# A graph network on one Trainium2 core: the transposes of running maxima one slot later, with half the descriptor scratch

## The chip, the core and the metric

The kernel runs on one core of one Trainium2 chip. The metric is device time in microseconds (us), the median of several executions. TensorE, the matrix engine, is PE in the profile (its weight loads are PEld); VectorE is DVE, ScalarE is ACT, GpSimd is POOL and SyncE is SP.

## The reference

Two graph layers over 3125 nodes with 128 features and 100000 edges that are sorted by destination:

```python
# layer 1: maximum over the messages of a node's edges
msgs = z[edge_dst] @ Wd + z[edge_src] @ Ws + edge_weight[:, None] * ww[None, :] + bm
agg = jax.ops.segment_max(msgs, edge_dst, num_segments=n)
agg = jnp.where(deg[:, None] > 0, agg, 0)
x = _layernorm(x + relu(z @ W1a + agg @ W1b + b1) @ W2 + b2)
# layer 2: two rounds of: mean over the neighbours, two matrices
mean = segment_sum(h[src], dst) / jnp.maximum(deg, 1.0)[:, None]
h = mean @ Wl.T + bl + h @ Wr.T           # relu after the first round
x = _layernorm(x + h)
```

## The kernel before

A first stage transforms the node rows once (the term with Ws) and stores them in HBM as the table zs_d. Then comes the edge loop. The edges are cut into 391 superbatches of 256, and two superbatches make a group: NG = 196 groups (the last has one superbatch). The edge loop does two things at once: it finds the largest message of each destination node, and it builds in SBUF the dense matrix adj of how many edges run from node to node, which layer 2 multiplies with.

For each group g the work passes through these steps.

- GpSimd gathers the source rows of the group's edges from zs_d, 128 rows at a time, four indirect DMAs for one group (`gathers`, L755), into a ring gring that holds GR = 4 groups. Before group g it waits until group g - 4 has been taken out of the ring.
- TensorE adds the edge weight's term (L1263) and transposes the gathered rows (L1266) into one of two PSUM banks (`rows_T`).
- VectorE runs a scan along the edges that keeps a running maximum and starts anew at each destination (`scan`, L921). The result goes to S, of which there are two entries; the scan of g starts from the last column of g - 1.
- VectorE makes 0/1 matrices by comparing keys (`one_hots`, L901 to L903) and a selector of the last edge of each node (`pick`, L911).
- TensorE transposes the running maxima back (`products`, L1276), and ScalarE copies them to St (`messages`, L636), of which there is one.
- TensorE picks out each node's maximum (L1289) and counts edges (L1292, L1295) (`adjacent`), and ScalarE copies the results into adj and aggT (L628, L629).

The order on each engine is written out by hand in numbered slots k. In slot k TensorE does `rows_T(k)`, `adjacent(k - 2)`, `products(k - 1)`; VectorE does `scan(k)`, then `one_hots(k - 1)` and `pick(k - 1)`; ScalarE does `adjacent(k - 2)`, `messages(k - 1)`. A slot has no fixed length: an engine goes on when its semaphores allow it.

Beside this, each of 25 node tiles of 128 nodes becomes complete somewhere along the loop. `turn(t)` is the slot from which its steps are counted: 3 slots after it TensorE sums degrees (`degrees`, L1308), 5 after it `values` (L1314 to L1316), 7 after it `outputs` (L1321, L1322), 11 `x1_transposed` (L1327), 14 `roots` (L1334); VectorE has `stats` 8 after it, `normed` 10, `three_parts` (L979 to L982) 11; SP stores the result. Pieces of layer 2's first sum over neighbours (`half_piece`, L1340) stand in the list PIECES by slot; the last five are fixed at slots NG - 3 to NG + 1, one a slot, and VectorE adds each to its sum (`add_piece`, L933). After the last group four longer sums follow (`DRAIN`, L1340); they need the parts of finished tiles, which SP loads (L415) once the buffers of the edge loop are free and once the parts of tile 22 are stored (L388). Then come layer 2's dense products and, from 1146 us on, its second sum over neighbours (L1452).

The indirect DMAs of GpSimd use descriptors that are kept in a part of SBUF; its size per partition is an argument of the program, dynamic_dma_scratch_size.

Of the kernel before, what the change touches and what calls it, by code (L numbers as in the profile page):

```python
# [47 lines left out]
def turn(t):  # L48
    return NG + 5 if t == NT - 1 else last_group(t)


def plan():
    made = []
    for p in range(5):
        s = 32 * p + 38
        for q in range(p):
            made.append((s, p, 4 * q, 4 * q + 4, True))
            s += 3
        s = max(s, 32 * p + 49)
        for j in range(p + 1):  # L60
            made.append((s, j, 4 * p, 4 * p + 4, j == 0))
            s += 2
# [6 lines left out]
DRAIN = ((NG + 4, 5, 0, 8), (NG + 8, 5, 8, 16), (NG + 10, 5, 16, LATE), (NG + 12, 6, 0, LATE))  # L69
# [10 lines left out]
def gnn_kernel(nc, x, src, dst, w, Wm, bm, W1, b1, W2, b2, W1lT, b1l, W1rT, W2lT, b2l, W2rT, out):  # L80
# [19 lines left out]
    with ctx:  # L100
# [6 lines left out]
        def carve(base, *shapes):  # L107
# [55 lines left out]
        AREA = 14752  # L163
# [8 lines left out]
            (f32, 2, 512), (f32, 512), (bf16, MR, 512), (f32, 2, 2, 2, W),  # L172
# [114 lines left out]
        SLOTS = NG + 5 + 17  # L287
# [275 lines left out]
        def _(act):  # L563
# [51 lines left out]
            def usual():  # L615
# [15 lines left out]
                def messages(g):  # L631
                    n = edges(g)
                    act.wait_ge(sT_ps, g + 1)
                    if g:
                        act.wait_ge(ae_ps, 2 * g)
                    nc.scalar.copy(St[:, 0:n], S_BANK[:, 0:n]).then_inc(st_sb, 1)  # L636
# [21 lines left out]
                for k in range(SLOTS):  # L658
                    if slots(k, 2) is not None:
                        adjacent(k - 2)  # L660
                    if slots(k, 1) is not None:
                        messages(k - 1)
# [140 lines left out]
        def _(dve):  # L803
# [90 lines left out]
            def usual():  # L894
# [18 lines left out]
                def scan(g):  # L913
# [3 lines left out]
                    if g >= 2:  # L917
                        dve.wait_ge(sT_ps, g - 1)
                    if g:
                        dve.wait_ge(scanned, g)  # L920
                    nc.vector.tensor_tensor_scan(S[:, g % 2, 0:n], mask[:, g % MR, 0:n], T_BANK[g % 2][:, 0:n],  # L921
                                                 S[:, (g + 1) % 2, 511:512] if g else 0.0, ALU.min, ALU.max).then_inc(scanned, 1)
# [61 lines left out]
                for k in range(SLOTS):  # L984
# [5 lines left out]
                    if slots(k, 1) is not None:  # L990
                        one_hots(k - 1)
                        pick(k - 1)
# [10 lines left out]
                    if k == NG + 11:  # L1003
                        add_piece(len(PIECES), 5, True)
                    if k == NG + 16:
# [185 lines left out]
        def _(pe):  # L1191
# [65 lines left out]
            def usual():  # L1257
# [12 lines left out]
                def products(g):  # L1270
# [4 lines left out]
                    for b in range(n // P):  # L1275
                        last = nc.tensor.transpose(S_BANK[:, b * P:(b + 1) * P], S[:, g % 2, b * P:(b + 1) * P], ident[:, :])  # L1276
                    last.then_inc(sT_ps, 1)

                def adjacent(g):
                    pe.wait_ge(st_sb, g + 1)  # L1280
                    pe.wait_ge(picked, g + 1)
                    for s in supers(g):
# [4 lines left out]
                        for u in range(2):  # L1287
                            b = s % 2 * 2 + u
                            nc.tensor.matmul(o[:, 384:384 + W], St[:, b * P:(b + 1) * P], sel[:, g % 2, u, s % 2, :],  # L1289
# [80 lines left out]
                for k in range(SLOTS):  # L1370
# [7 lines left out]
                    if slots(k, 2) is not None:  # L1378
                        adjacent(k - 2)
                    if slots(k, 1) is not None:  # L1380
                        products(k - 1)
# [155 lines left out]
```

## Time and profile before

| | |
|---|---|
| median of 3 runs | 1256.14 us (1254.8 to 1258.58) |
| profiled execution: time / span | 1259.05 us / 1257.2 us |
| busy in the span: PE, DVE, ACT, POOL | 1108.3, 851.6, 366.1, 749.2 us |
| mean granted TensorE clock | 0.811 of full speed |
| indirect DMAs of GpSimd | 782, mean 957 ns |

The span runs from the first to the last instruction; the profiled execution's time also holds what lies around it. Busy times of different engines overlap, so they do not add up to the span.

### The profile page before, as it was taken

How to read it: one execution, taken by the hardware profiler on the slowest of the kernel's cores; microseconds unless marked ns; L12 is line 12 of the kernel's file. 1: busy time of each engine (PE TensorE's matmuls, PEld its weight loads, DVE VectorE, ACT ScalarE, POOL GpSimd, SP SyncE). 2: the span in 40 equal slices, each digit the busy share in tenths (PEclk: the TensorE clock that was granted, in tenths of full speed). 3: DMA queues.
4: the chain of work that ended last, by engine and by line, in shares of the span. 5: the costliest groups of instructions: out<-in, count | busy, mean ns of one | idle time of the engine just before them, and what ended most of it. 6: DMA issues, size and time to landing. Idle time of an engine off the chain costs nothing.

```text
span 1257.2 us, 23186 instructions
## 1 busy us (share of the span) xinstructions
PE 1108.3 (88%) x6917; PEld 809.0 (64%) x6917; DVE 851.6 (68%) x3103; ACT 366.1 (29%) x1182; POOL 749.2 (60%) x789
## 2 busy tenths in 40 slices
PE   4499888998999887988999888999999999868998
PEld 3377766776777666766667766677666765445554
DVE  5366777767776787768777786867767983344444
ACT  2133333333333333333333332333323331121000
POOL 0577777777777777777777777777777750000000
PEclk9656678758776798778886698966969998888999
DMA  5333333334334343344433453333443433431110
GB/s 140 101 81 83 83 94 90 88 84 107 88 91 102 89 106 92 88 99 105 105 87 93 99 120 95 94 87 93 119 108 99 97 77 93 131 110 45 31 33 23
DMA packets 114570, 114.75 MB, mean 91 GB/s; under 512 B 23376, under 2 KB 99623, under 8 KB 114439
## 3 DMA queue, kind: packets, MB, share of 16 engines
q1 hardware_dynamic: 87354, 60.68, 18.6%
q0 software_dynamic: 25024, 51.30, 17.2%
q10 hardware_dynamic: 2061, 1.20, 0.4%
q8 instruction: 60, 0.98, 0.3%
q14 instruction: 71, 0.58, 0.2%
HBM read 100.42 MB, written 12.68 MB: 90 GB/s over the span
## 4 chain that ended last, share of the span: by engine, by line
POOL 47%; PE 26%; issue 17%; DMA 5%; DVE 2%; SPq 1%; ACTq 0%; ACT 0%; POOLq 0%; DVEq 0%
POOL area L755 47%; PE bank L1452 8%; PE bank L1340 3%; PE bank L1289 3%; PE bank L1266 3%; DMA area<-zs_d,area 3%; PE bank L1292 2%; PE bank L1276 2%; PE bank L1263 1%; DMA r_d<-area 1%; PE bank L1430 1%; PE bank L1416 1%; PE bank L1308 1%; DMA adj_w<-in_L_gnn_Wm_dram 1%; DMA area<-x_d 1%
## 5 line engine op out<-in xcount | busy, mean ns | idle before, releaser
L755 POOL DMA_INDIRECT area<-zs_d,area x782 | 748.1, 957 | 276.4 <-issue 233.8
L921 DVE TENSOR_TENSOR_SCAN area<-area,bank 128x512 f32<-128x512 bf16 x196 | 249.1, 1271 | 254.5 <-PE bank L1266 253.8
L628 ACT CAST adj_w<-bank 128x325 f32 x391 | 176.0, 450 | 636.3 <-PE bank L1295 617.2
L1289 PEld LDWEIGHTS bank<-area 128*128 128x128 f32 x1564 | 264.5, 239 | 38.3 <-issue 13.3
L1289 PE MATMUL bank<-area 128*128 128x13 f32 x1564 | 270.0, 286 | 17.2 <-issue 13.2
L902 DVE TENSOR_SCALAR area<-area 128x325 bf16<-128x325 f16 x782 | 251.4, 321 | 0.0
L1266 PE MATMUL bank<-ident,area 128*128 128x128 f32 x782 | 158.5, 336 | 69.0 <-DMA area<-zs_d,area 68.8
L901 DVE TENSOR_SCALAR area<-area 128x128 bf16<-128x128 f16 x782 | 210.7, 269 | 0.0
L1292 PE MATMUL bank<-area 128*128 128x325 bf16 x782 | 209.0, 356 | 0.0
L1266 PEld LDWEIGHTS bank<-ident,area 128*128 128x128 f32 x782 | 101.3, 166 | 129.3 <-DMA area<-zs_d,area 88.8
L1276 PE MATMUL bank<-ident,area 128*128 128x128 f32 x782 | 158.9, 338 | 0.0
L636 ACT COPY area<-bank 128x512 f32<-128x512 f32 x196 | 116.3, 594 | 41.5 <-PE bank L1276 41.1
L1340 PE MATMUL bank<-adj_w,area 128*128 128x512 bf16 (+3 forms) x525 | 120.8, 375 | 4.6 <-DMA area<-parts_d 2.8
L1276 PEld LDWEIGHTS bank<-ident,area 128*128 128x128 f32 x782 | 107.9, 175 | 14.2
L1452 PE MATMUL bank<-area,adj_w 128*128 128x384 bf16 (+1 forms) x625 | 110.0, 330 | 2.0 <-DVE area L1041 2.0
L1263 PE MATMUL bank<-area,ww 9*128 9x512 bf16 x196 | 87.9, 448 | 15.3 <-DMA area<-wp_d 15.3
L1292 PEld LDWEIGHTS bank<-area 128*128 128x128 bf16 x782 | 95.8, 159 | 0.0
L1452 PEld LDWEIGHTS bank<-area,adj_w 128*128 128x128 bf16 (+1 forms) x625 | 59.8, 99 | 52.3 <-issue 13.9
L1340 PEld LDWEIGHTS bank<-adj_w,area 128*128 128x128 bf16 (+1 forms) x525 | 46.6, 102 | 55.2 <-issue 17.3
L1295 PE MATMUL bank<-area 128*128 128x25 bf16 x390 | 81.0, 208 | 0.0
L903 DVE TENSOR_TENSOR area<-area 128x25 bf16<-128x25 bf16 x391 | 69.2, 177 | 0.0
L629 ACT COPY area<-bank 128x13 f32 x391 | 67.2, 172 | 0.0
(149 smaller groups left out, 809.7 us busy)
## 6 DMA issues: line engine op xcount, KB each, us to landing
area<-mask_d SPq DMA_DIRECT2D x195, 128.0 KB
area<-zs_d,area POOLq DMA_INDIRECT x782
area<-wp_d SPq DMA_DIRECT2D x585, 3.0 KB
area<-parts_d SPq DMA_DIRECT2D x16, 384.0 KB, 7.9
zr_d<-area SPq DMA_DIRECT2D x24, 128.0 KB, 2.5
area<-zr_d SPq DMA_DIRECT2D x6, 512.0 KB, 4.7
parts_d<-area SPq DMA_DIRECT2D x23, 96.0 KB
adj_w<-in_x_dram SPq DMA_DIRECT2D x3, 512.0 KB, 5.6
```

Of the source, the lines that this page charges most:

```text
L628: nc.scalar.copy(adj[:, :, bass.ds(at, W)], A_BANK[s % 2][:, 0:COLS].rearrange("p (h w) -> p h w", w=W))
L636: nc.scalar.copy(St[:, 0:n], S_BANK[:, 0:n]).then_inc(st_sb, 1)
L755: pool.indirect_dma_start(gring[:, g % GR * 4 + s % 2 * 2 + u, :], None, zs_d[0:N, :], bass.IndirectOffsetOnAxis(ap=src_n[:, u, s:s + 1], ...
L901: nc.vector.tensor_scalar(hot_l[:, r, u, :], i_key[:, 0:P], lo_n[:, u, s:s + 1], None, ALU.is_equal)
L902: nc.vector.tensor_scalar(hot_d[:, r, u, :], i_key[:, 0:COLS], key_n[:, u, s:s + 1], None, ALU.is_equal)
L921: nc.vector.tensor_tensor_scan(S[:, g % 2, 0:n], mask[:, g % MR, 0:n], T_BANK[g % 2][:, 0:n], S[:, (g + 1) % 2, 511:512] if g else 0.0, AL ...
L1266: last = nc.tensor.matmul(o[:, b * P:(b + 1) * P], gring[:, g % GR * 4 + b, :], ident[:, :], start=False, stop=b == n // P - 1, is_transpo ...
L1276: last = nc.tensor.transpose(S_BANK[:, b * P:(b + 1) * P], S[:, g % 2, b * P:(b + 1) * P], ident[:, :])
L1289: nc.tensor.matmul(o[:, 384:384 + W], St[:, b * P:(b + 1) * P], sel[:, g % 2, u, s % 2, :], start=u == 0, stop=u == 1)
L1292: last = nc.tensor.matmul(o[:, 0:COLS], hot_l[:, r, u, :], hot_d[:, r, u, :], start=u == 0, stop=u == 1 and s == 0)
L1340: last = nc.tensor.matmul(o[:, 0:n], row[0:k, i * F:(i + 1) * F], adj[0:k, h, 512 * j:512 * j + n], start=start and i == 0, stop=stop and ...
L1452: last = nc.tensor.matmul(bank[t % 3][0:k, 0:3 * F], adj[0:kh, h, c:c + k], gparts[0:kh, h, :], start=n == 0 and h == t0, stop=h == NT - 1)
```

## The change

The transposes of running maxima move from slot k - 1 to slot k - 2, and everything that depends on them moves one slot with them: `adjacent` from k - 2 to k - 3, `one_hots` and `pick` from k - 1 to k - 2, `messages` from k - 1 to k - 2, the node tiles' turns, the pieces of layer 2 up to the fixed last five, and the DRAIN sums. On TensorE and ScalarE the order of the two steps within a slot turns round. S has three entries instead of two and St two instead of one, which takes 1024 more words (4096 bytes) of a partition; the descriptor scratch goes from 8192 to 4096 bytes of a partition. The SP loop keeps its length, and so do the ring of gathered rows and the two PSUM banks.

```diff
 def turn(t):
-    return NG + 5 if t == NT - 1 else last_group(t)
+    return NG + 6 if t == NT - 1 else last_group(t) + 1
 def plan():
-        s = 32 * p + 38
+        s = 32 * p + 39
-        s = max(s, 32 * p + 49)
+        s = max(s, 32 * p + 50)
-DRAIN = ((NG + 4, 5, 0, 8), (NG + 8, 5, 8, 16), (NG + 10, 5, 16, LATE), (NG + 12, 6, 0, LATE))
+DRAIN = ((NG + 5, 5, 0, 8), (NG + 9, 5, 8, 16), (NG + 11, 5, 16, LATE), (NG + 13, 6, 0, LATE))
-        AREA = 14752
+        AREA = 15776
-            (f32, 2, 512), (f32, 512), (bf16, MR, 512), (f32, 2, 2, 2, W),
+            (f32, 3, 512), (f32, 2, 512), (bf16, MR, 512), (f32, 2, 2, 2, W),
-        SLOTS = NG + 5 + 17
+        SLOTS = NG + 6 + 17
 # ScalarE
-                    if g:
-                        act.wait_ge(ae_ps, 2 * g)
-                    nc.scalar.copy(St[:, 0:n], S_BANK[:, 0:n]).then_inc(st_sb, 1)
+                    if g >= 2:
+                        act.wait_ge(ae_ps, 2 * (g - 1))
+                    nc.scalar.copy(St[:, g % 2, 0:n], S_BANK[:, 0:n]).then_inc(st_sb, 1)
-                        adjacent(k - 2)
-                    if slots(k, 1) is not None:
-                        messages(k - 1)
+                        messages(k - 2)
+                    if slots(k, 3) is not None:
+                        adjacent(k - 3)
 # VectorE
-                    if g >= 2:
-                        dve.wait_ge(sT_ps, g - 1)
+                    if g >= 3:
+                        dve.wait_ge(sT_ps, g - 2)
-                    nc.vector.tensor_tensor_scan(S[:, g % 2, 0:n], mask[:, g % MR, 0:n], T_BANK[g % 2][:, 0:n],
-                                                 S[:, (g + 1) % 2, 511:512] if g else 0.0, ALU.min, ALU.max).then_inc(scanned, 1)
+                    nc.vector.tensor_tensor_scan(S[:, g % 3, 0:n], mask[:, g % MR, 0:n], T_BANK[g % 2][:, 0:n],
+                                                 S[:, (g + 2) % 3, 511:512] if g else 0.0, ALU.min, ALU.max).then_inc(scanned, 1)
-                    if slots(k, 1) is not None:
-                        one_hots(k - 1)
-                        pick(k - 1)
+                    if slots(k, 2) is not None:
+                        one_hots(k - 2)
+                        pick(k - 2)
-                    if k == NG + 11:
+                    if k == NG + 12:
-                    if k == NG + 16:
+                    if k == NG + 17:
 # TensorE
-                        last = nc.tensor.transpose(S_BANK[:, b * P:(b + 1) * P], S[:, g % 2, b * P:(b + 1) * P], ident[:, :])
+                        last = nc.tensor.transpose(S_BANK[:, b * P:(b + 1) * P], S[:, g % 3, b * P:(b + 1) * P], ident[:, :])
-                            nc.tensor.matmul(o[:, 384:384 + W], St[:, b * P:(b + 1) * P], sel[:, g % 2, u, s % 2, :],
+                            nc.tensor.matmul(o[:, 384:384 + W], St[:, g % 2, b * P:(b + 1) * P], sel[:, g % 2, u, s % 2, :],
-                        adjacent(k - 2)
-                    if slots(k, 1) is not None:
-                        products(k - 1)
+                        products(k - 2)
+                    if slots(k, 3) is not None:
+                        adjacent(k - 3)
 # the program
-    nc = bacc.Bacc("TRN2", target_bir_lowering=False, num_devices=1, dynamic_dma_scratch_size=8192)
+    nc = bacc.Bacc("TRN2", target_bir_lowering=False, num_devices=1, dynamic_dma_scratch_size=4096)
```

## Rows read from the trace of the kernel before

**Rows 1.** Page, part 4: the chain that ended last, by engine and line.

```profile
POOL 47%; PE 26%; issue 17%; DMA 5%; DVE 2%; SPq 1%; ACTq 0%; ACT 0%; POOLq 0%; DVEq 0%
POOL area L755 47%; PE bank L1452 8%; PE bank L1340 3%; PE bank L1289 3%; PE bank L1266 3%; DMA area<-zs_d,area 3%; PE bank L1292 2%; PE bank L1276 2%; PE bank L1263 1%; DMA r_d<-area 1%; PE bank L1430 1%; PE bank L1416 1%; PE bank L1308 1%; DMA adj_w<-in_L_gnn_Wm_dram 1%; DMA area<-x_d 1%
```

**Rows 2.** Line L755: duration (ns), first and last start; idle before (us, times).

```profile
L755 POOL DMA_INDIRECT area<-zs_d,area x782: 940/944/1143, 40.7 to 1025.9; - x196
...
  issue: 233.8, 767
...
  PE bank L1266: 4.3, 14
```

**Rows 3.** Waits, whole span: us in total, times, longest us.

```profile
PE bank L1266 <- DMA area<-zs_d,area: 68.8, 49, 2.9
...
PEld bank L1289 <- ACT area L636: 11.2, 15, 0.9
```

**Rows 4.** Busy time by stretch: length, then PE, PEld, DVE, ACT, POOL, clock, DMA, GB/s.

```profile
740.00:1000.00 260.00, 240.44 (x1595) 175.25 (x1593) 196.67 (x729) 85.06 (x286) 197.18 (x207) 0.84 0.40 100
...
1027.00:1046.00 19.00, 17.05 (x128) 11.80 (x126) 13.53 (x50) 5.94 (x22) 0.00 (x0) 0.95 0.37 101
...
1046.00:1050.00 4.00, 4.00 (x11) 1.68 (x12) 2.68 (x11) 0.30 (x1) 0.00 (x0) 0.50 0.87 256
```

**Rows 5.** Timeline, 500 to 512 us: start, duration (us), engine, line.

```profile
504.50 0.49 DVE L902 TENSOR_SCALAR area<-area 128x325 bf16<-128x325 f16 x1
...
505.06 0.29 DVE L902 TENSOR_SCALAR area<-area 128x325 bf16<-128x325 f16 x1
```

**Rows 6.** Timeline of PE, 1005 to 1075 us.

```profile
1018.87 0.39 PE L1321 MATMUL bank<-w,area 128*128 128x128 f32 x2
...
1019.50 1.47 PE L1340 MATMUL bank<-adj_w,area 128*128 128x512 bf16 x6
...
1022.47 0.66 PE L1266 MATMUL bank<-ident,area 128*128 128x128 f32 x4 [1.19 <-DMA area<-zs_d,area]
...
1025.25 2.74 PE L1340 MATMUL bank<-adj_w,area 128*128 128x512 bf16 x6
...
1028.73 0.52 PE L1289 MATMUL bank<-area 128*128 128x13 f32 x4
...
1030.16 0.63 PE L1276 MATMUL bank<-ident,area 128*128 128x128 f32 x4
...
1046.36 7.99 PE L1340 MATMUL bank<-adj_w,area 128*128 128x512 bf16 x24
...
1055.22 5.35 PE L1340 MATMUL bank<-adj_w,area 128*128 128x512 bf16 x24
```

**Rows 7.** Chain that ended last, 985 to 1150 us: start, us, what.

```profile
1018.43 4.00 DMA area<-zs_d,area
...
1070.55 4.09 DMA area<-scale_d
```

**Rows 8.** Timeline of DVE, 1015 to 1076 us.

```profile
1028.94 1.28 DVE L921 TENSOR_TENSOR_SCAN area<-area,bank 128x512 f32<-128x512 bf16 x1 [0.95 <-PE bank L1266]
1030.13 0.67 DVE L933 TENSOR_TENSOR area<-bank,area 128x512 f32<-128x512 f32 x1
1030.72 0.25 DVE L901 TENSOR_SCALAR area<-area 128x128 bf16<-128x128 f16 x1
...
1032.41 0.20 DVE L911 TENSOR_TENSOR area<-area 128x52 f32<-128x52 bf16 x1
1033.02 0.75 DVE L921 TENSOR_TENSOR_SCAN area<-area,bank 128x256 f32<-128x256 bf16 x1 [0.40 <-PE bank L1266]
...
1038.95 0.29 DVE L982 TENSOR_TENSOR area<-area 128x128 bf16<-128x128 f32 x1
```

**Rows 9.** Line L415 (SP): starts, and from issue to landing.

```profile
L415 SPq DMA_DIRECT2D area<-parts_d x3: 370/582/2996, 1039.8 to 1040.8; - x3
...
DMA to landing us min/median/max: 6.3/7.9/8.3
```

## The prediction

> **What bounds the kernel now.** I read the chain that ended last first. GpSimd holds 47% of it, all of it the indirect gathers of L755, and "issue" another 17% [rows 1]. That makes one ask whether the gathers ever stand still, so the second view is that line. There are 782 gathers, median 0.944 us. The idle time before them is 233.8 us with "issue" as its end in 767 cases and 4.3 us with TensorE as its end in 14 cases [rows 2]. Both come to 0.305 us a time, so the 14 are not waits for TensorE: the gap before a gather is always the same 0.3 us, and the ring of four groups has always been free in time. Busy 748.1 us (782 times the mean of 957 ns) and gaps of 233.8 + 4.3 = 238.1 us make 986.2 us, which is the whole stretch from the first gather's start at 40.7 to the last one's end at about 1026.9. GpSimd issues gathers back to back for 986 of the 1257 us of the span, and four of them (5.0 us) make one group.
>
> The third view is the waits. TensorE waits for gathered rows, 68.8 us in 49 cases, and its weight loads wait only 11.2 us for the copy of the transposed maxima [rows 3]; I take that second row as what the change can remove in TensorE's loop. The fourth view, by stretch, warns against the busy share: TensorE is busy 240.4 of 260 us between 740 and 1000, yet at a granted clock of 0.84 [rows 4], so it is stretched by a lower clock while the gathers set the pace. A step that shortens TensorE's, VectorE's or ScalarE's part of a slot gains nothing before 1027 us. After that the gathers are over, TensorE is busy 17.05 of 19 us up to 1046 [rows 4], and there the order of work does count.
>
> **The change part by part.** *Inside the loop.* No instruction is added or removed per group. TensorE still does one `rows_T`, one `products`, one `adjacent` a slot, VectorE one scan and one set of compares. The wait of the maxima's consumers on ScalarE's copy goes: at most 11.2 us [rows 3], off the path, so I cost it at nothing. It would be worth its 11.2 us only if TensorE set the pace. New in a slot: `products` now stands before `adjacent`, so the compares for the second superbatch, which wait for an `adjacent` of the same slot, get it 0.63 us later (four transposes of L1276 [rows 6]). VectorE is busy 196.67 of 260 us [rows 4], so the 5.0 us group leaves it 1.2 us, and what queues behind the compares (the next scan) has that much cover. Without the cover each group would cost up to 0.63 us, 196 x 0.63 = 123 us; the cover is twice that, so I take 0.
>
> *The scratch.* The trace shows no row for room in it. From below: no gap is longer than the usual 0.3 us [rows 2], so the present size never stops a gather, and a smaller one cannot make one faster by that road; the gain is 0. From above: a gather lands 4.00 us after it was issued [rows 7] and takes 0.94 us to issue, so 4.94 / 1.25 = about four are on the way at a time. If half the scratch holds only three, the pace would be 4.94 / 3 = 1.65 us, 0.40 us more for each, 782 x 0.40 = +310 us; with room for two, 2.47 us each, +955 us. Nothing between is likely: either four fit, and it costs 0, or it costs hundreds. I take 0, since the present room shows no trace of being used up, and keep the other end for a rival. The Trainium skill, in DMA: Bandwidth & Descriptors, Terms and The descriptor swizzle, gives 16 bytes for a descriptor and nine read and nine write descriptors per DMA engine for a transfer to 128 partitions; an estimate from that page is 4096 / 16 / 9 = 28 gathers in the halved rings, against 16 that the four-group ring lets out. By it the halving costs nothing; no run here shows how the room is counted.
>
> *The end of the loop.* Here the extra slot is paid. The gathers' pace still fixes when group 193 comes: its last rows are awaited, 1.19 us, and are transposed at 1022.47 [rows 6]. What TensorE must do between there and the first DRAIN sum at 1046.36 [rows 6] grows by what now lies one slot behind. One is an `adjacent` and a `products` of one group: from 1028.73 (L1289) to the end of L1276 at 1030.16 + 0.63 = 1030.79, 2.06 us. The other is `outputs` of tile 22, formerly in slot 192 and now behind `rows_T(193)`: from 1018.87 to 1019.50, 0.63 us [rows 6]. Together +2.69 us on TensorE, so the sum would start at 1049.05.
>
> It also needs the parts that SP loads. The load goes out at 1039.8, right after the last part of tile 22 is made on VectorE (1038.95 + 0.29) [rows 8, 9], and the soonest lands 6.3 us later, at 1046.1 [rows 9]: just in time for 1046.36. I take the shortest of the three landings for the first, which the row doesn't say. What is late next is this. Behind the scan of group 193 VectorE has one set of compares more before tile 22's parts, from 1030.72 to 1032.61, 1.89 us, and one addition of a piece more, 0.67 us [rows 8]. From below, its idle times of 0.95 and 0.40 us [rows 8] take up 1.35 of these 2.56, and the load is 1.2 us later: landed at 1047.3, hidden. From above, VectorE's additions wait for TensorE's pieces, which come later and later by the 2.69 us; followed through slot by slot with these durations, tile 22's parts come 4.1 us later and the first load lands at 1050.2. The sum then starts between 1049.05 and 1050.2, +2.7 to +3.8 us. I take the middle, **+3.3 us**.
>
> Is it given back? From 1046 to 1065 TensorE runs the DRAIN sums without a break, then the chain goes through SP's stores and loads in one queue to the scale's landing (4.09 us from 1070.55 [rows 7]). All of it is tied to tile 24, whose turn moved with the rest; I see no slack that would take it up.
>
> *Sum.* The profiled execution: span 1257.2 + 3.3 = 1260.5, with the 1.85 us around it 1262.3. That execution was 2.9 us above the median of the runs, so the median goes from 1256.14 to **1259.4 us** (+0.26%). Runs of this kernel spread by 0.3%, so less than that cannot be told from no change.
>
> **The rivals.**
>
> *The gathers speed up (the other side).* Gathers take 957 ns on average against a median of 944 [rows 2], so 782 x 0.013, by busy time 748.1 - 738.2 = 9.9 us, is lost above the usual duration, the longest 1.143 us. VectorE's compares show the other half: one took 0.49 us beside another of 0.29 us [rows 5]. So the two engines get in each other's way, and the moved compares could miss the gathers. For a gain of 0.3% (3.8 us) on top of the 3.3, 7.1 of the 9.9 us must go. Against it: the compares still start right behind the scan of the slot, and the scan behind the gathered rows. All 9.9 us gone would give 1249.5; at the point where it decides, 1252. Chance 0.08. The Trainium skill, in SBUF — State Buffer, Who interferes with whom, says that a VectorE operation in a two-port mode and a GpSimd operation block each other for the whole instruction. By that, all 1564 compares of L901 and L902 could hold a gather for their 0.27 to 0.32 us, some 460 us; the trace shows 9.9, so only part of a gather can be held.
>
> *The gathers slow down.* The same place with the other sign: the second superbatch's compares come up to 0.63 us later and meet the next gather more often. If half as much again is lost (+5.0), 1264.4; a fifth more (+2.0), 1261.4. Chance 0.20.
>
> *The clock at the end gives it back.* Two stretches after 1022 us ran slowly: a piece of 2.74 us where another took 1.47, and the first DRAIN sum of 7.99 us where as many matmuls later took 5.35 [rows 6]. In the second the granted clock was 0.50, the level of 1.2 GHz [rows 4]; I take the first for the same. If TensorE, with more work and as few pauses, is granted 2.4 GHz there, 1.27 + 2.64 = 3.9 us come back: 1255.5. For it: one more group of work is packed behind the last gathers. Against it: the pauses before the first sum remain. Chance 0.12.
>
> *The scratch is too small.* +310 us or more: 1566 or beyond. Chance 0.03.
>
> **How the numbers follow.** The forecast itself has 0.57; of that a third (0.19) lies above +3.8 us, since its own upper end touches that bound and chance meetings of the engines move it by 1 to 2 us; 0.38 lie within. Within 0.3%: 0.38 + 0.12 = 0.50. Slower: 0.19 + 0.20 + 0.03 = 0.42. Faster: 0.08. The range takes in the clock's case below and the slower gathers above, 1253.5 to 1264.4; outside remain most of the faster rival, the scratch and the far ends, under 2 in 10. The likeliest case alone: 1257.5 to 1261.5.
>
> **What the profile after would show.** The gathers: still 782 without a gap over 0.31 us, median 0.944 us, the last ending within 3 us of 1026.9. The waits of the weight loads of L1289 for L636 near nothing, with the time unmoved. One `products` and one `adjacent` more between the last group's rows and the first DRAIN sum, that sum 2.7 to 3.8 us later, perhaps with TensorE waiting for the parts. The second sum of layer 2 starting that much after 1146 us, and as long as before. Wrong it would be if gathers show gaps over 0.3 us (scratch), if their mean moves by over 5 ns (4 us in all), or if the first sum runs at full clock.

## The result, and the profile after

The changed kernel takes 1262.03 us (median of 26 runs, 1256.57 to 1269.82) against 1257.42 us for the kernel before (26 runs, 1253.64 to 1260.65): a ratio of 1.0041, 95% interval 1.0026 to 1.0055, so 3.3 to 6.9 us slower, where +3.3 us (1.0026) was forecast. Its times also lie nearly twice as far apart. In the first series below the same kernel gave 1.0058 (1.0042 to 1.0075). All ratios leave out slow executions, of which there was one, of after_filled (2066.7 us).

First the line of the gathers in the profile after: duration of one (ns, shortest, median, longest), first and last start, and the idle time before them.

```profile
L755 POOL DMA_INDIRECT area<-zs_d,area x782: 940/944/1358, 41.3 to 1026.7; - x196
...
  issue: 236.3, 775
...
  PE bank L1266: 1.8, 6
```

They are what they were [rows 2]: the same median, 236.3 + 1.8 = 238.1 us of gaps, to the tenth those of before. From the first start (41.28) to the last one's end (1026.75 + 0.94) they take 986.4 us, before 986.2. What is lost is not lost in the gathers.

The waits over the whole span (us in total, times, longest):

```profile
PE bank L1266 <- DMA area<-zs_d,area: 60.8, 51, 3.0
...
PE bank L1340 <- DMA area<-parts_d: 11.3, 9, 3.9
...
PEld bank L1289 <- ACT area L636: 1.0, 1, 1.0
```

The wait that the change removes is nearly gone, 1.0 instead of 11.2 us [rows 3], and TensorE gets nothing for it: at the pieces of layer 2's first sum it now waits for SP's load of finished tiles' parts, 11.3 us in 9 cases (2.8 in 4 before). I take it that it reaches these pieces sooner; no run tests that, and with the old order this wait was 3.6 us in scratch_only and 6.5 us in before_filled.

The end of the loop, TensorE's timeline. [rows 6] has the same lines of before.

```profile
1018.18 1.09 PE L1266 MATMUL bank<-ident,area 128*128 128x128 f32 x4 [2.00 <-DMA area<-zs_d,area]
1019.07 1.06 PE L1276 MATMUL bank<-ident,area 128*128 128x128 f32 x4
...
1025.74 0.38 PE L1263 MATMUL bank<-area,ww 9*128 9x512 bf16 x1
1026.05 0.66 PE L1266 MATMUL bank<-ident,area 128*128 128x128 f32 x4
1026.55 0.60 PE L1276 MATMUL bank<-ident,area 128*128 128x128 f32 x4
...
1034.92 0.28 PE L1263 MATMUL bank<-area,ww 9*128 9x256 bf16 x1
...
1052.65 6.88 PE L1340 MATMUL bank<-adj_w,area 128*128 128x512 bf16 x24 [1.39 <-DMA area<-parts_d]
...
1060.40 5.35 PE L1340 MATMUL bank<-adj_w,area 128*128 128x512 bf16 x24
```

The line at 1034.92 is the edge weights' term of the last, half-sized group (its 256 columns give it away); before it started at 1032.34. The first DRAIN sum starts at 1052.65 where it started at 1046.36, and 1.39 us of that it waits for the parts. Counted from the end of the gathers, the sum comes after 24.96 us instead of 19.49. The second DRAIN sum (last line) comes 32.71 us after the gathers instead of 28.35; from its start to the end of the span it is 201.2 us, before 202.0. So the loss lies between the last gather and that sum. Layer 2's second sum over neighbours (L1452) has its first matmul at 1143.1 us, before at 1139.9 (the 1146 us given above is where its second stretch starts), and lasts as long within 1 us.

The load that the first sum waits for, in the timeline of SP and in the chain that ended last:

```profile
1045.32 0.32 SPq L388 DMA_DIRECT2D parts_d<-area  x1
1045.81 4.42 SPq L415 DMA_DIRECT2D area<-parts_d  x3
```

```profile
1045.00 0.30 DVE area L982
1045.32 0.32 SPq L388
1045.64 0.05 issue
1045.81 6.71 DMA area<-parts_d
```

It goes out at 1045.8 instead of 1039.8 [rows 9], right behind the store of tile 22's parts, which VectorE finishes at 1045.30. Last, the granted clock by stretches (columns as in [rows 4]):

```profile
1015.00:1020.00 5.00, 3.00 (x19) 2.58 (x17) 3.42 (x13) 0.52 (x2) 3.78 (x5) 0.82 0.50 123
1020.00:1025.00 5.00, 5.00 (x23) 3.63 (x23) 3.47 (x15) 1.59 (x5) 3.78 (x5) 0.50 0.29 80
1025.00:1030.00 5.00, 5.00 (x36) 3.42 (x35) 3.25 (x11) 2.12 (x7) 2.08 (x3) 0.99 0.20 49
```

After the wait of 2.00 us at 1018 TensorE ran at 0.50, the level of 1.2 GHz, up to about 1025, with one of the last groups' work in that stretch. The kernel before has a shorter stretch of this kind, from 1024.39 to 1027.93 us (granted clock 0.52), around its slow piece of 2.74 us [rows 6]:

```profile
1024.39 1.07 PE L1276 MATMUL bank<-ident,area 128*128 128x128 f32 x4
...
1027.93 0.38 PE L1263 MATMUL bank<-area,ww 9*128 9x512 bf16 x1
```

### The profile page after: what moved, and what is told of

It is laid out like the page before. It is cut to its first block, busy times and chain, and to the rows that moved or that the text cites. A ratio compares the mean times of both kernels' runs of the same rounds, so it can differ in the third digit from the quotient of the medians.

```text
span 1261.6 us, 23184 instructions
## 1 busy us (share of the span) xinstructions
PE 1115.8 (88%) x6917; PEld 823.9 (65%) x6917; DVE 856.2 (68%) x3103; ACT 376.5 (30%) x1182; POOL 749.4 (59%) x789
## 3 DMA queue, kind: packets, MB, share of 16 engines
q1 hardware_dynamic: 87354, 60.68, 18.5%
q0 software_dynamic: 25024, 51.30, 17.2%
## 4 chain that ended last, share of the span: by engine, by line
POOL 45%; PE 27%; issue 17%; DMA 6%; DVE 3%; SPq 2%; ACTq 0%; ACT 0%; POOLq 0%; DVEq 0%
POOL area L755 45%; PE bank L1452 8%; PE bank L1340 4%; PE bank L1289 3%; PE bank L1266 3%; PE bank L1292 2%; DMA area<-parts_d 2%; PE bank L1276 2%; PE bank L1263 1%; DMA area<-zs_d,area 1%; PE bank L1430 1%; DMA r_d<-area 1%; PE bank L1308 1%; PE bank L1416 1%; DMA adj_w<-in_L_gnn_Wm_dram 1%
## 5 line engine op out<-in xcount | busy, mean ns | idle before, releaser
L755 POOL DMA_INDIRECT area<-zs_d,area x782 | 748.3, 957 | 277.1 <-issue 236.3
L1289 PEld LDWEIGHTS bank<-area 128*128 128x128 f32 x1564 | 271.1, 245 | 30.8 <-issue 15.7
L1289 PE MATMUL bank<-area 128*128 128x13 f32 x1564 | 275.9, 289 | 9.8 <-ACT area L629 3.8
L1266 PE MATMUL bank<-ident,area 128*128 128x128 f32 x782 | 161.3, 341 | 60.9 <-DMA area<-zs_d,area 60.8
L901 DVE TENSOR_SCALAR area<-area 128x128 bf16<-128x128 f16 x782 | 214.1, 274 | 0.5 <-PE bank L1295 0.5
L1292 PE MATMUL bank<-area 128*128 128x325 bf16 x782 | 212.0, 360 | 0.0
L1266 PEld LDWEIGHTS bank<-ident,area 128*128 128x128 f32 x782 | 103.2, 168 | 123.6 <-DMA area<-zs_d,area 83.7
L1276 PE MATMUL bank<-ident,area 128*128 128x128 f32 x782 | 149.2, 325 | 0.0
L1340 PE MATMUL bank<-adj_w,area 128*128 128x512 bf16 (+3 forms) x525 | 117.7, 368 | 13.5 <-DMA area<-parts_d 11.3
L1276 PEld LDWEIGHTS bank<-ident,area 128*128 128x128 f32 x782 | 119.2, 172 | 0.4
L1452 PE MATMUL bank<-area,adj_w 128*128 128x384 bf16 (+1 forms) x625 | 110.1, 330 | 2.6 <-DVE area L1041 2.6
L1263 PE MATMUL bank<-area,ww 9*128 9x512 bf16 x196 | 90.1, 460 | 16.2 <-DMA area<-wp_d 16.1
L1452 PEld LDWEIGHTS bank<-area,adj_w 128*128 128x128 bf16 (+1 forms) x625 | 59.7, 99 | 53.2 <-issue 14.1
```

Of the source, the lines that this page charges most:

```text
L755: pool.indirect_dma_start(gring[:, g % GR * 4 + s % 2 * 2 + u, :], None, zs_d[0:N, :], bass.IndirectOffsetOnAxis(ap=src_n[:, u, s:s + 1], ...
L901: nc.vector.tensor_scalar(hot_l[:, r, u, :], i_key[:, 0:P], lo_n[:, u, s:s + 1], None, ALU.is_equal)
L1266: last = nc.tensor.matmul(o[:, b * P:(b + 1) * P], gring[:, g % GR * 4 + b, :], ident[:, :], start=False, stop=b == n // P - 1, is_transpo ...
L1289: nc.tensor.matmul(o[:, 384:384 + W], St[:, g % 2, b * P:(b + 1) * P], sel[:, g % 2, u, s % 2, :], start=u == 0, stop=u == 1)
L1292: last = nc.tensor.matmul(o[:, 0:COLS], hot_l[:, r, u, :], hot_d[:, r, u, :], start=u == 0, stop=u == 1 and s == 0)
L1340: last = nc.tensor.matmul(o[:, 0:n], row[0:k, i * F:(i + 1) * F], adj[0:k, h, 512 * j:512 * j + n], start=start and i == 0, stop=stop and ...
```

## The experiments

Two theories stood against each other. END: the loss arises behind the last gathers only, from one more group's work there. LOOP: the new order costs inside the loop. SCRATCH (the smaller descriptor scratch) stood beside them, and CLOCK came up on the way. To compare profiles I cut the end into two stretches: A, from the end of the last gather to the weights' term of the last group on TensorE, says how late TensorE is; B, from there to the first DRAIN sum, says what is left to do; what of B the first sum spent waiting for the load of the parts has a column of its own. "Second sum" is the second DRAIN sum's start after the last gather. All are starts read from each run's timelines, one execution each. Two of the five fixed pieces (1.46 us each) fall into B, but three in pieces_later and none in pieces_sooner.

| kernel | ratio to before, 95% interval | gathers, us | A | B | of B, wait for parts | second sum | clock, last 10 us of the gathers |
|---|---|---|---|---|---|---|---|
| before | 1 | 986.2 | 5.5 | 14.0 | 0 | 28.4 | 0.88 |
| scratch_only | 1.0019 (1.0006 to 1.0031) | 987.9 | 4.3 | 14.2 | 0 | 26.9 | 1.00 |
| before_filled | 1.0000 (0.9981 to 1.0018) | 985.2 | 6.6 | 14.4 | 0.82 | 27.2 | 1.00 |
| pieces_sooner | 0.9996 (0.9981 to 1.0012) | 986.4 | 4.4 | 12.4 | 0 | 23.6 | 1.00 |
| changed | 1.0041 (1.0026 to 1.0055) | 986.4 | 7.2 | 17.7 | 1.39 | 32.7 | 0.66 |
| after_again | 1.0058 (1.0042 to 1.0075) | 986.6 | 8.5 | 17.0 | 0.63 | 33.6 | 0.57 |
| tail_only | 1.0061 (1.0048 to 1.0073) | 987.6 | 9.5 | 17.0 | 0.71 | 34.7 | 0.50 |
| pieces_later | 1.0046 (1.0023 to 1.0069) | 986.0 | 3.7 | 17.0 | 0 | 26.9 | 1.00 |
| parts_first | 1.0085 (1.0055 to 1.0115) | 985.8 | 8.2 | 21.5 | 0 | 37.6 | 0.56 |
| groups_back | 1.0077 (1.0054 to 1.0100) | 986.5 | 11.8 | 16.6 | 2.59 | 36.2 | 0.83 |
| groups_back_half | 1.0047 (1.0028 to 1.0065) | 987.1 | 4.0 | 16.2 | 2.50 | 27.8 | 1.00 |
| after_filled | 1.0038 (1.0023 to 1.0053) | 991.4 | 9.1 | 17.5 | 1.84 | 32.8 | 1.00 |
| two_slots | 1.0129 (1.0094 to 1.0164) | 990.7 | 16.7 | 19.8 | 1.18 | 44.4 | 0.94 |
| scratch_512 | 1.2986 (1.2948 to 1.3024) | 1362.7 | – | – | – | – | – |

**The yardstick.** The changed kernel again, no edit.

> The changed kernel once more, beside the kernel before on the same chip, as the yardstick for the others. Both theories expect a ratio of 1.003 to 1.0055. Theory END (the time is lost behind the last gathers: one group's products and adjacent more on TensorE, and the load of the tiles' parts later) expects the gathers to end within 1 us of those of the kernel before, counted from their start, and the first DRAIN sum 3 to 7 us later. Rival LOOP (the new order costs inside the edge loop) expects the gathers to take over 2 us longer.

Measured: ratio 1.0058, just above the expected 1.003 to 1.0055. Between the two theories END's side came: gathers 986.6 us, first sum 25.4 us after the last gather (19.5 before).

**The scratch alone.**

```diff
-    nc = bacc.Bacc("TRN2", target_bir_lowering=False, num_devices=1, dynamic_dma_scratch_size=8192)
+    nc = bacc.Bacc("TRN2", target_bir_lowering=False, num_devices=1, dynamic_dma_scratch_size=4096)
```

> The kernel before with the descriptor scratch halved and nothing else. END and LOOP: ratio 0.998 to 1.002, gathers with a median of 944 ns and no gap over 0.32 us. Rival SCRATCH (the smaller scratch costs the time): ratio 1.003 or more, with gaps over 0.32 us or a longer mean.

Measured: 1.0019, inside the range of END and LOOP at its upper edge, with the interval just off 1. The gathers' line:

```profile
L755 POOL DMA_INDIRECT area<-zs_d,area x782: 940/946/1160, 41.3 to 1028.1; - x196
...
  issue: 234.8, 770
...
  PE bank L1266: 3.4, 11
```

Gaps are 238.2 us as ever and none is longer than 0.32 us, so no gather waited for room. What is longer is the gathers' busy time, 749.7 against 748.1 us. It may be that the smaller scratch moves the SBUF tensors and deals the meetings with VectorE anew, but no run shows where the tensors lie; the profile of one execution doesn't settle whether these 1.6 us are the kernel's. The changed kernel, with the same scratch, shows 748.3.

**The later slot at the end only.** The order of before up to slot NG - 9, with the pieces of layer 2 up to the last five in their old slots; from NG - 8 on, and for the tiles from 22 on, the changed one.

```diff
+LATER = NG - 8
-    return NG + 6 if t == NT - 1 else last_group(t) + 1
+    if t == NT - 1:
+        return NG + 6
+    return last_group(t) + (1 if last_group(t) + 3 >= LATER else 0)
...
# TensorE; ScalarE and VectorE alike
+                    if k < LATER:
+                        if slots(k, 2) is not None:
+                            adjacent(k - 2)
+                        if slots(k, 1) is not None:
+                            products(k - 1)
+                    if k > LATER:
                         if slots(k, 2) is not None:
                             products(k - 2)
                         if slots(k, 3) is not None:
                             adjacent(k - 3)
```

> The other way round: the order of the kernel before up to slot NG - 9, the later slot only for the last eight groups and the tiles from 22 on. END: the whole loss is there, ratio 1.003 to 1.0055, first DRAIN sum 3 to 7 us later than in the kernel before. LOOP: 0.999 to 1.002.

Measured: the whole loss, 1.0061 (just above the expected range), with the order of the first 188 slots untouched. LOOP falls as the place of this loss. Two things limit what it shows: the groups' steps and the tiles' turns move together here, and TensorE's wait of 2.79 us for VectorE (below) isn't in the changed kernel's profile.

**The groups back in their old slots, eight before the end.** The converse of it: slot NG - 8 does two groups' steps, the later ones follow the old order; the tiles' turns stay.

```diff
+BACK = NG - 8
# TensorE; ScalarE and VectorE alike
-                    if slots(k, 2) is not None:
-                        products(k - 2)
-                    if slots(k, 3) is not None:
-                        adjacent(k - 3)
+                    if k <= BACK:
+                        if slots(k, 2) is not None:
+                            products(k - 2)
+                        if slots(k, 3) is not None:
+                            adjacent(k - 3)
+                    if k >= BACK:
+                        if slots(k, 2) is not None:
+                            adjacent(k - 2)
+                        if slots(k, 1) is not None:
+                            products(k - 1)
```

> The changed kernel whose last eight groups go back to the slots of the kernel before (slot NG - 8 does two groups' products and adjacent), the tiles' turns and DRAIN sums staying as changed. END: TensorE has 2.06 us less behind the last gathers, tile 22's parts come 2 to 4 us earlier, and the ratio falls to 0.999 to 1.002. LOOP: nothing changes in the first 188 groups, so the ratio stays at 1.003 to 1.0055.

Measured: a miss, 1.0077. A is 11.8, the second largest, and B 16.6, of which the sum waits 2.59 us for the parts:

```profile
1055.22 7.03 PE L1350 MATMUL bank<-adj_w,area 128*128 128x512 bf16 x24 [2.59 <-DMA area<-parts_d]
```

So TensorE's own share of B did come down to 14.0, as with the old order. TensorE never waited for gathered rows after 1010 us: the double slot's work had not been caught up when the gathers ended. I had priced the double slot at nothing.

**The same, half a loop ahead of the end** (`BACK = NG // 2`).

> The changed kernel whose groups go back to the slots of the kernel before from slot 98 on, so that the slot with two groups' work lies half a loop ahead of the end. END: the ratio falls to 0.999 to 1.003 and the first DRAIN sum starts 17 to 21 us after the last gather, as in the kernel before (19.5) and not 25 as in the changed one. BUBBLE (the last run with groups moved back was slow because its double slot came eight groups before the end) says the same. The rival, that the moved tiles' turns and DRAIN slots carry the loss by themselves, expects 1.004 or more and 23 us or more.

Measured: 1.0047, against END's expectation and as the rival had it, by which the moved turns and DRAIN sums carry the loss by themselves. Its profiled execution speaks for END (A 4.0, first sum 20.2 us after the last gather, second sum at 27.8), but at 1258.82 us it is below the median of 1259.79. B is 16.2 because of a wait:

```profile
1032.83 0.28 PE L1273 MATMUL bank<-area,ww 9*128 9x256 bf16 x1
...
1049.06 6.43 PE L1350 MATMUL bank<-adj_w,area 128*128 128x512 bf16 x23 [2.50 <-DMA area<-parts_d]
```

Without the 2.50 us, B would be 13.7. The parts are still late, since tile 22's steps stand one slot later. That explains some 2 of the 6 us; the rest of the ratio its profile doesn't show. So the rival stands: how the loss divides between the groups' steps and the tiles' turns is not shown.

**The loads ahead of the stores.** SP issues L415 before tile 22's two stores.

```diff
                     for t in tiles(k, 14):
-                        store_x1(t)
+                        if t < NT - 3:
+                            store_x1(t)
...
+                store_x1(NT - 3)
                 sp.wait_ge(ae_ps, NS)
```

> The changed kernel, with SP issuing the three loads of finished tiles' parts before tile 22's two stores instead of behind them. If the load is what the first DRAIN sum waits for, the loads leave 1 to 2 us sooner, the sum's wait (1.39 and 0.63 us in the two profiles of the changed kernel) goes, and the ratio falls by about 0.001 to 1.003 to 1.005. If TensorE's own work sets the sum, nothing changes: 1.004 to 1.006.

Measured: a miss, 1.0085. The wait for the parts is gone, and a longer one stands in its place, on TensorE:

```profile
1053.93 0.79 PE L1323 MATMUL bank<-w,area 128*128 128x128 f32 x2 [4.73 <-DVE area L956]
1055.57 6.72 PE L1342 MATMUL bank<-adj_w,area 128*128 128x512 bf16 x23 [0.33 <-issue]
```

and on VectorE:

```profile
1052.88 0.35 DVE L954 SCALAR_TENSOR_TENSOR area<-bank,cols,area 128x128 f32<-128x128 f32 x1 [4.77 <-DMA parts_d<-area]
```

VectorE's `hidden` of tile 23 (here L954 to L956) waits until tile 22's stores have landed, and these now stand behind three loads in the queue. I had overlooked who waits for the stores.

**The fixed pieces one slot later.**

```diff
-        made.append((NG - 3 + j, j, 20, LATE, j == 0))
+        made.append((NG - 2 + j, j, 20, LATE, j == 0))
```

> The changed kernel with the last five pieces of layer 2's first sum one slot later too, so that everything in the last slots is moved alike. The fixed pieces put one addition on VectorE (0.67 us) ahead of tile 22's parts and one piece (1.46 us) on TensorE. Expected: the load of the parts 0.5 to 2 us sooner, ratio 1.003 to 1.0055. If the fixed pieces were the larger part of the loss, 1.001 to 1.002.

Measured: 1.0046, inside the wide expectation. The load of the parts goes out 14.6 us after the last gather, in the changed kernel 18.1, and the sum doesn't wait for it. The profile is of one of its faster executions (1257.81 us in a spread of 1255.15 to 1268.24), in which TensorE's clock stays up: A 3.7, B 17.0, and the first sum in 5.14 us. One fixed piece has gone from A into B here; by an estimate with its 1.46 us, A and B would be about 5.2 and 15.5 with the pieces where the changed kernel has them. The first sum comes 20.7 us after the last gather, against 18.5 in scratch_only and 19.5 before; the second, at 26.9, no later than in scratch_only:

```profile
1030.41 0.28 PE L1263 MATMUL bank<-area,ww 9*128 9x256 bf16 x1
...
1047.36 5.14 PE L1340 MATMUL bank<-adj_w,area 128*128 128x512 bf16 x23
```

**One slot more still.** Transposes in slot k - 3, four entries of S, scratch 2048 bytes, turns, pieces and DRAIN sums one slot further.

```diff
-                        products(k - 2)
-                    if slots(k, 3) is not None:
-                        adjacent(k - 3)
+                        products(k - 3)
+                    if slots(k, 4) is not None:
+                        adjacent(k - 4)
```

> The changed kernel with one slot more still (transposes in slot k - 3, everything behind them one later, four entries of S, descriptor scratch 2048 bytes, which takes its room). END: each slot behind the last gathers costs alike, so 3 to 7 us more than the changed kernel, ratio to the kernel before 1.007 to 1.012, first DRAIN sum 28 to 33 us after the last gather. Rival CLOCK (the changed kernel was slow by a chance fall of the clock near the end, not by the work in the extra slot): ratio 1.006 or less.

Measured: 1.0129, more than the END expectation's upper end. Without the wait for the parts B rises by the same step again: 14.0, 16.3, 18.6. A rises to 16.7, which is more than a slot's work, and a wait for parts stands in it:

```profile
1031.43 2.34 PE L1340 MATMUL bank<-adj_w,area 128*128 128x512 bf16 x5 [3.06 <-DMA area<-parts_d]
...
1047.60 0.28 PE L1263 MATMUL bank<-area,ww 9*128 9x256 bf16 x1
```

Tile 21's parts are stored in the very slot in which the fixed pieces want them. Further back, at 962 us, TensorE was so late that gathers waited for it, one of them 3.82 us. CLOCK's bound of 1.006 is far exceeded; but the granted clock fell here too (0.50 in the 10 us behind the last gather), so the ratio alone doesn't say that the extra slot's work costs by itself. The steps of B do.

**TensorE kept busy near the end.** The four transposes of `products` done twice for 13 groups, in the changed kernel and in the kernel before.

```diff
-                    for b in range(n // P):
+                    for b in list(range(n // P)) * (2 if NG - 16 <= g < NG - 3 else 1):
```

> The changed kernel in which TensorE does the four transposes of running maxima twice for 13 groups, NG - 16 to NG - 4 (the same values into the same bank, 0.63 us more a slot at 2.4 GHz), so that it waits less for gathered rows near the end. Theory CLOCK (most of the loss is that TensorE falls to 1.2 GHz after a wait of 2 us or more for gathered rows just before the last ones and so has more left behind them): no such wait after 1005 us, granted clock 0.9 or more in the last 10 us of the gathers, second DRAIN sum 27 to 30 us after the last gather instead of 33, ratio 1.000 to 1.003. Theory WORK (the extra slot's work alone): the second sum at 33 us or later, ratio 1.004 to 1.007.

> The kernel before with the same doubled transposes for the groups NG - 16 to NG - 4. CLOCK: the kernel before has such falls near its end in some executions too, so its ratio is 0.998 to 1.000 and its times lie closer together. WORK: TensorE has 13 x 0.63 us more to do, of which what is not waiting time shows: 1.000 to 1.002.

Measured: inconclusive. The changed kernel's ratio is 1.0038, hardly below the 1.0041 and 1.0058 without it; its profiled execution, the slowest of them (1268.98 us, median 1259.96), kept a clock of 1.00 in all the last 50 us of the gathers, and its second sum came as late as WORK says (32.8). It had come into the stretch late: gathers waited for TensorE, and took 991.4 us in all.

```profile
946.82 2.34 PE L1340 MATMUL bank<-adj_w,area 128*128 128x512 bf16 x5 [2.46 <-DMA area<-parts_d]
...
983.95 1.04 PE L1276 MATMUL bank<-ident,area 128*128 128x128 f32 x8
```

```profile
959.60 0.95 POOL L755 DMA_INDIRECT area<-zs_d,area  x1 [3.59 <-PE bank L1266]
```

The first doubled transposes are those at 983.95, so what held this gather is the changed kernel's order as it stands, after a wait of TensorE for parts and a stretch at a granted clock of 0.57 (940 to 960 us). With the doubled transposes it never caught up. The kernel before shows 1.0000.

**The fixed pieces sooner, in the kernel before.**

```diff
-        made.append((NG - 3 + j, j, 20, LATE, j == 0))
+        made.append((NG - 5 + j, j, 20, LATE, j == 0))
...
-                    for t in tiles(k, 14):
+                    for t in tiles(k, 12):
                         store_x1(t)
```

> The kernel before with the last five pieces of layer 2's first sum two slots sooner (NG - 5 to NG - 1) and each tile's store of its parts two slots sooner on SP, so that two of the pieces (1.46 us each) fall where TensorE waits for gathers. If work behind the last gathers is what the end costs, the first DRAIN sum comes 1 to 3 us sooner, ratio 0.997 to 0.999. If the chain through tile 23 (values, outputs) sets it, 1.000.

Measured: the mechanism as expected, B 12.4 and the second sum at 23.6 us, the earliest of all; the time not, 0.9996 (0.9981 to 1.0012). A gain of up to 2.4 us may be in it, and can't be told from none. No version that beats the kernel before was found.

**How small the scratch may be.** The kernel before with 512 bytes.

> The kernel before with a descriptor scratch of 512 bytes of a partition, a sixteenth of its size and an eighth of the changed kernel's, and nothing else. If the scratch is nowhere near used up at 4096 bytes, this shows where it would be: with room for fewer than the four gathers that are on the way at a time, the gathers' pace is 4.94 us divided by their number, 1.65 us with three (+310 us, 1566 us in all) or 2.47 us with two (+955 us). If four still fit, or room is counted in another way: 1252 to 1260 us and no gap over 0.32 us.

Measured: 1627.95 us, +374 us (1566 us, +310, was the price worked out for room for three). Timeline of GpSimd, at its start and later:

```profile
40.36 1.09 POOL L755 DMA_INDIRECT area<-zs_d,area  x1 [38.06 <-DMA zs_d<-adj_w]
41.76 0.94 POOL L755 DMA_INDIRECT area<-zs_d,area  x1 [0.30 <-issue]
43.00 0.94 POOL L755 DMA_INDIRECT area<-zs_d,area  x1 [0.30 <-issue]
46.42 0.95 POOL L755 DMA_INDIRECT area<-zs_d,area  x1 [2.48 <-issue]
...
500.94 0.94 POOL L755 DMA_INDIRECT area<-zs_d,area  x1 [2.09 <-issue]
502.19 0.94 POOL L755 DMA_INDIRECT area<-zs_d,area  x1 [0.30 <-issue]
503.43 0.94 POOL L755 DMA_INDIRECT area<-zs_d,area  x1 [0.30 <-issue]
504.68 0.95 POOL L755 DMA_INDIRECT area<-zs_d,area  x1 [0.30 <-issue]
507.72 0.94 POOL L755 DMA_INDIRECT area<-zs_d,area  x1 [2.08 <-issue]
```

At this size the gathers look like this: the usual gap three times, then one of 2.1 us. In the other profiles no gap over 0.32 us is there but those that wait for TensorE (after_filled, two_slots). With the 16 bytes of a descriptor and the nine on each side of an engine that the Trainium skill, DMA: Bandwidth & Descriptors, Terms and The descriptor swizzle, gives (for a transfer of 1 MiB to 128 partitions), an estimate for this size is 512 / 16 / 9 = 3.6 gathers. The trace's start agrees, where three go and the fourth waits, and after that every fourth. That the price came near is luck in part: a gather lands 2.5 us after its start here (median), so by the usual pace of 1.25 us two to three are on the way at a time and not four. The later gaps end some 3.0 us after the start of the gather before them (504.68 to 507.72), when that one too has had its 2.5 us; so the room isn't given back gather by gather, and how it is isn't shown.

## Why the prediction was right, and where it was too low

**The bound.** Right for the changed kernel's two profiles. The gathers set the loop: 986.2 us before, 985.2 to 987.9 in eleven of the profiles, and the two longer ones with room enough (after_filled, two_slots) are those where TensorE became late enough to hold them. The removed wait was worth nothing. I had not foreseen the longer wait for the load of the parts, 11.3 for 2.8 us, which I argue has taken its place.

**The scratch.** Right that 4096 bytes hold what is on the way: scratch_512 shows what too little looks like, and no gap like it occurs. The "about four on the way" was taken from one landing of 4.00 us, the upper end of the 2.4 to 4.0 us in scratch_512; by its median it is two to three. Whether the smaller scratch by itself costs up to 2 us (scratch_only) stays open.

**The end, TensorE's and VectorE's extra group.** The step was right in kind and size. B is 14.0, 14.2 and 14.4 with the old order and 17.7, 17.0 and 17.0 with the new one (changed, after_again, tail_only), +3.0 on the means (17.2 - 14.2). Without the waits for the parts it is 13.6 to 14.2 and 16.3: +2.3 for the group's `products` and `adjacent`, which were worked out at 2.06. (The forecast's 0.63 us for tile 22's `outputs` fall into A.) The parts' load is what ends last, as taken for the upper end: the sum waits 1.39 and 0.63 us for it. From `rows_T(193)` to the sum, as the forecast counted, the changed kernel takes 26.60 us (1026.05 to 1052.65) and the kernel before 23.89: +2.71, at the lower end of +2.7 to +3.8. That this fits so well is luck in part: the old stretch holds the 3.5 us at the low clock (1024.39 to 1027.93), and by the estimate below some 1.6 us of it would go at 1.00, which makes about +4.3.

**What was mis-sized.** The forecast took the last gathers' rows to be reached by TensorE as promptly as before ("the gathers' pace still fixes when group 193 comes"). In the changed kernel's two profiles A is 7.2 and 8.5 us instead of 5.5, and 9.5 in tail_only. `rows_T(193)` did not wait for the gathers in the profile after: it started at 1026.05 instead of 1022.47, which is 2.8 us later counted from the last gather. In each of these the granted clock was 0.50 to 0.66 over the last 10 us of the gathers, after a wait of TensorE of 2.00 (for rows, changed), 2.47 (for rows, after_again) or 2.79 us (for VectorE, tail_only). The last two, from their own timelines:

```profile
1012.19 1.12 PE L1266 MATMUL bank<-ident,area 128*128 128x128 f32 x4 [2.47 <-DMA area<-zs_d,area]
```

```profile
1019.39 1.19 PE L1348 MATMUL bank<-area,w1r 128*128 128x128 f32 x4 [2.79 <-DVE area L953]
```

What the clock is worth in A is an estimate from the timelines: in the profile after, TensorE's work from 1018.18 to 1025.74 took 7.56 us, where the same lines at 1.00 take about 4.3; in the kernel before, 1024.39 to 1027.93 took 3.54 for about 1.9. The difference, 1.6 us, and the 0.63 us of tile 22's `outputs` are about the 1.8 by which A grew. With the clock at 1.00 there, A would be about 5.2 with the new order (pieces_later, its moved piece put back) and is 4.3 with the old (scratch_only).

So +3.0 from B and +1.8 to +4.0 from A put the first sum 5.5 to 7.0 us later, outside the +2.7 to +3.8 that were worked out; the shorter first sum gives 0.6 to 1.1 back up to the second one, which comes 4.4 to 6.4 us later. The medians moved by 4.6 (changed), 6.9 (after_again) and 7.9 us (tail_only). The measured 1262.03 us lies inside the forecast's range and just above its likeliest case (1257.5 to 1261.5). I had put the clock among the rivals with the opposite sign alone, as something that would give time back.

**What stays open.** Whether the change makes that fall of the clock more likely, or whether these executions had it by chance. Four of the five profiles with the later slot at the end and no doubled work have it before the last gather (changed, after_again, tail_only and parts_first; not pieces_later), and two_slots has it right behind. With the old order there, the kernel before has a shorter one (0.88), scratch_only and pieces_sooner have none in the last 10 us, and groups_back, with its double slot, has one (0.59 and 0.83 in the last two 10 us). The wider spread of the changed kernel's times (13 against 7 us) fits the first. So does the mean granted clock, which is on record for every execution: tail_only's six have 0.796 to 0.810, median 0.806, where 17 of the kernel before beside them have 0.804 to 0.819, median 0.811; and the changed kernel's median is 0.797 (after_again). These means are over the whole span and don't say where the clock was lower. The experiment that was to take the waits away (after_filled) brought its own lateness and tells nothing of this.

What it does tell is that the new order can cost inside the loop too, since its gathers were held for some 4 us (three gaps at 951, 960 and 970 us) before its edit came into play. How often the changed kernel does this no run shows; its two profiles have no such gap.

Last, what the extra group costs in time, apart from what moved with it. In the execution with the clock up (pieces_later) the second sum comes no later than with the old order, and groups_back_half, which has no extra group's work at the end but keeps the later turns, is as slow as the changed kernel. So that the loss arises behind the last gathers is shown; how it divides between the group's work, the moved turns and the clock is argued from single profiles.

**The rivals.** Gathers: 782 with 748.3 and 748.5 us busy in the two profiles of the changed kernel, 748.1 before, so neither sped up nor slowed down by what counts. (That the 9.9 us above the usual are the compares' doing was argued; the longest gathers of the profile after stand beside other work of VectorE too, as told below.) The scratch too small: not at this size. The clock giving time back: the first sum was indeed shorter (6.88 and 7.26 us for 7.99), 0.7 to 1.1 us of the 2.6 that were priced; in pieces_later's profile all of it came back (5.14).

## What to carry to other kernels

A slot added to this hand-written pipeline was free in the changed kernel's two profiles as long as another engine set the pace, and was paid at the end, where that engine has stopped: count the work that then lies behind its last delivery, and what waits behind that work on other queues. A wait that is removed off the critical path can come back at the next thing the engine reaches early. Don't take the place of the last delivery as fixed: ask how late the engine that consumes it is at that point, and at which clock it runs. Before a step at the end is moved, list who waits for the stores beside it (parts_first), and don't concentrate two slots' work where only a few slots are left to absorb it (groups_back).

## What the runs showed of the hardware

A gather of 128 rows of 512 bytes holds GpSimd 0.94 us, with a gap of 0.30 us before the next, at a scratch of 2048, 4096 and 8192 bytes (two_slots, changed, before); at 512 bytes the gap before every fourth is 2.1 us. In that run a gather lands 2.5 us (median; 2.4 to 4.0) after its issue; the 4.00 us that the forecast used was at the upper end. Single gathers take up to 0.4 us longer, in no profile more: in the profile after the longest is 1.36 us at 198.73, where 0.944 is usual, and beside it VectorE ran the last compare of a group and then a tile's parts (L979 to L982). TensorE at 1.2 GHz did its work behind a 2 us wait in 1.3 to 1.8 times the time, by line: `products` took 1.06 us at 1019.07 in the profile after and 0.60 at 1026.55.
